# A three-column power, a floor on ScalarE and a later start of GpSimd's products in a conditioned quantized FFN

## Chip, cores and metric

One NeuronCore of one Trainium2 chip runs the kernel. The metric is device time of one launch in microseconds. Engines are named as in the profile: PE (TensorE matmul), PEld (its weight load), DVE (VectorE), ACT (ScalarE), POOL (GpSimd), SP (the queue that issues the DMAs).

## The reference

x has 128 batches of 32 tokens with 256 features: 4096 rows. Cut to what matters:

```python
q_emb = relu(cond @ W3 + b3)
h     = relu(((n * x + sum_tokens(x)) * q_emb[:, None, :]) @ W2 + b2)
s     = 127 / clip(max(abs(h)), 1e-5);   hq = round(h * s)
x1, x3 = split((hq / s) @ w13.T)               # 704 columns each
gated = square(relu(x1)) * x3
inner = gated * rsqrt(mean(gated * gated) + 1e-5) * norm_w
s2    = 127 / clip(max(abs(inner)), 1e-5); iq = round(inner * s2)
out   = x + (iq / s2) @ w2.T
```

## The kernel before

The rows are cut into 32 tiles of 128. Every engine has an instruction stream written by hand; a step s of each stream works on several tiles at once, and the semaphores named after a tile (`ss_ready`, `peak_ready`, ...) hold them together. Steps 4 to 23 are a hardware loop of four steps a round, in which the values waited for stand in registers and are worked out by the engine's sequencer; the steps before and after it are written out with constants. `done(engine, sem, t)` waits until tile t has passed that semaphore.

In step s, in this order:

- **PE**: the two up products of tile s (`up`, ps_x, L448), the product of the conditioned row of tile s+3 (`condition`, ps_h, L432), the transposes of hq of s+1 (L440) and of gq of s-2 (L457), the down product of s-3 (`down`, ps_out, L475). It runs `condition` only when POOL has finished zT of that tile.
- **ACT**: r and rr of s (relu and square of x1, L555 and L558), hq of s+2 (the rounded conditioned row, L538), xqT of s+1 (L542), gg of s (the square of the gated row, with its sum ss, L574), iqT of s-2 (L546).
- **DVE** (`live_step`): g of s (the gated row, L596), gq of s-1 (three instructions, L645 twice and L649; they need `powers`), the token sums of s+5 (`sum_tokens`, total, L635), hb of s+3 with its row maximum over 127, inv1 (`bias_max`, L622), then 127/max in two small instructions (`hidden_scale`, per_inv1 L628 and rec1 L630), the floor from ss (`gate_floor`, L606) and a wait until that floor is written, the result y of s-3 (`residual`, L661), and the row maximum of the weighted square (`gate_peak`, gg, L610, below called the peak).
- **POOL**: zT of s+4 in three instructions (`scale_x`: L354 the product, L357 total_q, L362 the sum), var of s (ss plus eps into `squares`, L380), `powers` of s (L390: the peak and the variance to the power -0.5), step2 (L392) and inv2 (L395), which undo the scale in `residual`.
- **SP**: loads x two ways, stores y.

The lines that set the order and that the change touches:

```python
def hidden_normed(t):                                  # ACT, t = s + 2
    done(act, rec1_ready, t)
    act.activation(hq[...], hb[...], ACT.Relu, scale=rec1[...])
...
gate_floor(s)                                          # DVE, live_step
done(dve, floor_ready, s)
residual(s.ahead(-DOWN_BEHIND))
gate_peak(s)
...
pool.tensor_tensor(powers[...], squares[...], minus_half[:], ALU.pow)
```

Of the kernel before, what the change touches and what calls it, by code (L numbers as in the profile page):

```python
# [37 lines left out]
P = 128  # L38
# [21 lines left out]
UNROLL = 4  # L60
# [3 lines left out]
def adaln_ffn_kernel(nc, x, x_turned, head, w_cond, b2, w13, w2, norm_w, out):  # L64
# [18 lines left out]
    with ExitStack() as ctx:  # L83
        def sb(name, shape, dt=F32):
            return ctx.enter_context(nc.sbuf_tensor(name, shape, dt))
# [4 lines left out]
        def sem(name):  # L90
            return ctx.enter_context(nc.semaphore(name))
# [14 lines left out]
        minus_half = sb("minus_half", [P, 2])  # L106
# [29 lines left out]
        y = sb("y", [P, 4, D])  # L136

        per_inv1 = sb("per_inv1", [P, 2])
        rec1 = sb("rec1", [P, 2])
        inv1 = sb("inv1", [P, UNROLL])  # L140
        ss = sb("ss", [P, 2])
        floor = sb("floor", [P, 2])

        squares = sb("squares", [P, 2, 2])
        powers = sb("powers", [P, 2, 2])
        step2 = sb("step2", [P, 2])
        inv2 = sb("inv2", [P, UNROLL])


# [57 lines left out]
        step2_ready = sem("step2_ready")  # L207
# [49 lines left out]

        def product_bank(t):
            return ps_x1[:, 0, :] if t.first_is(TILES - 3) else ps_h[:, :] if t.first_is(TILES - 2) else ps_out[:, :]

        def slot(t):
            return t.j if t.ahead(2).live else t.j + 2
# [62 lines left out]
        def _(pool):  # L325

            pool.memset(ident[:], 0.0).then_inc(pool_const, 1)
            for column, number in ((minus_half, -0.5), (eps_col, NORM_EPS)):
                pool.memset(column[:], number).then_inc(pool_const, 1)
            pool.wait_ge(pool_const, 3)  # L330
# [16 lines left out]
            def scale_x(t):  # L347

                batches = bass.ds(t.index * PER, PER)
                if t.first_is(1):  # L350
                    pool.wait_ge(qemb_ready, 2)
                x_loaded(pool, t)
                done(pool, h_ready, t.ahead(-2))
                pool.tensor_tensor(zT[:, t.j, :, :, :], xT[:, t.q, :, :, :], qemb_n[:, :, batches].unsqueeze(3).to_broadcast([P, KD, PER, N]),  # L354
                                   ALU.mult).then_inc(xq_ready, 1)
                done(pool, total_ready, t)
                pool.tensor_tensor(total_q[:, t.j, :, :], total[:, t.j, :, :], qemb[:, :, batches], ALU.mult).then_inc(total_q_ready, 1)  # L357
                done(pool, xq_ready, t.ahead(-1))
# [11 lines left out]
            def step(s):  # L370
                if s.ahead(SCALE_AHEAD).live:
                    scale_x(s.ahead(SCALE_AHEAD))
                if s.first_is(0):
                    pool.wait_ge(normw_loaded, 16)
                    pool.tensor_tensor(normw_squared[:], normw_rows[:], normw_rows[:], ALU.mult).then_inc(normw_squared_ready, 1)
                t = s
                if t.live:

                    done(pool, ss_ready, t)
                    pool.tensor_tensor(squares[:, t.j, 1:2], ss[:, t.j:t.j + 1], eps_col[:], ALU.add).then_inc(var_ready, 1)  # L380
                if s.first_is(0):
                    split_down(0, 2)
                if s.first_is(1):
                    split_down(2, 4)
                t = s
                if t.live:

                    done(pool, var_ready, t)
                    done(pool, peak_ready, t)
                    pool.tensor_tensor(powers[:, t.j, :], squares[:, t.j, :], minus_half[:], ALU.pow).then_inc(powers_ready, 1)  # L390
                    done(pool, powers_ready, t)
                    pool.tensor_tensor(step2[:, t.j:t.j + 1], squares[:, t.j, 0:1], powers[:, t.j, 0:1], ALU.mult).then_inc(step2_ready, 1)  # L392
                    done(pool, step2_ready, t)
# [117 lines left out]
        def _(act):  # L511
# [21 lines left out]

            def hidden_normed(t):

                done(act, rec1_ready, t)
                done(act, turn_h_ready, t.ahead(-2))
                act.activation(hq[:, t.j, :], hb[:, t.j, :], ACT.Relu, scale=rec1[:, t.j:t.j + 1]).then_inc(hq_ready, 1)  # L538

            def leave_turn_hidden(t):  # L540
                done(act, turn_h_ready, t)
# [7 lines left out]
            def step(s):  # L549
                t = s  # L550
                if t.live:

                    done(act, x1_ready, t)
                    done(act, hb_ready, t)
                    act.activation(r[:, t.j, :].rearrange("p (b n) -> p b n", b=2), ps_x1[:, :, 0:HB], ACT.Relu,  # L555
                                   scale=inv1[:, t.q:t.q + 1]).then_inc(r_ready, 1)
# [31 lines left out]
        def _(dve):  # L588
# [3 lines left out]
            def gate(t):  # L592

                done(dve, x3_ready, t)
                done(dve, rr_ready, t)
                dve.scalar_tensor_tensor(out=g[:, t.j, :].rearrange("p (b n) -> p b n", b=2), in0=ps_x3[:, :, 0:HB],  # L596
                                         scalar=inv1[:, t.q:t.q + 1], in1=rr[:, t.j, :].rearrange("p (b n) -> p b n", b=2),
                                         op0=ALU.mult, op1=ALU.mult).then_inc(g_ready, 1)

            def gate_floor(t):  # L600

                if t.first_is(0):
                    dve.wait_ge(normw_squared_ready, 1)
                done(dve, ss_ready, t)
                lowest = (QUANT_FLOOR / QMAX) ** 2
                dve.tensor_scalar(floor[:, t.j:t.j + 1], ss[:, t.j:t.j + 1], lowest, lowest * NORM_EPS, ALU.mult, ALU.add).then_inc(floor_ready, 1)  # L606

            def gate_peak(t):

                dve.tensor_tensor_reduce(out=gg[:, t.j, :], in0=gg[:, t.j, :], in1=normw_squared[:], scale=float(H) / QMAX ** 2,  # L610
                                         scalar=floor[:, t.j:t.j + 1], op0=ALU.mult, op1=ALU.max, accum_out=squares[:, t.j, 0:1]).then_inc(peak_ready, 1)

            def hidden_waits(t):

# [5 lines left out]
            def bias_max(t):  # L620

                dve.tensor_tensor_reduce(out=hb[:, t.j, :], in0=ps_h[:, 0:D], in1=b2_rows[:], scale=1.0 / QMAX, scalar=QUANT_FLOOR / QMAX,  # L622
                                         op0=ALU.add, op1=ALU.max, accum_out=inv1[:, t.q:t.q + 1]).then_inc(hb_ready, 1)

            def hidden_scale(t):
                col = slice(t.j, t.j + 1)
                done(dve, hb_ready, t)
                dve.reciprocal(per_inv1[:, col], inv1[:, t.q:t.q + 1]).then_inc(per_inv1_ready, 1)  # L628
                done(dve, per_inv1_ready, t)
                dve.tensor_scalar(rec1[:, col], per_inv1[:, col], QMAX, None, ALU.mult).then_inc(rec1_ready, 1)  # L630

            def sum_tokens(t):

# [54 lines left out]
            def live_step(s):  # L688
# [92 lines left out]
```

## Time and profile before

| | us |
|---|---|
| median of 3 runs | 191.1 (190.83 to 191.55) |
| the profiled execution | 190.88 |
| its span | 189.1 |
| what lies around the span | 1.78 |
| busy: PE, DVE, ACT, POOL | 177.6, 163.2, 132.5, 102.5 |

The granted clock is full in all 40 slices of the profile. A time in a row is us from the start of the span; in a timeline the first number is the start of an instruction, the second how long it took, and a bracket at the end gives the idle time ahead of it and what ended that. In the chain of waits a row is a piece of the work that ended last: its start, its length, the engine and the line.

### The profile page before, as it was taken

The page shows a single profiled execution, that of the slowest core. Times are in us where ns is not written, and L with a number is a line of the kernel's source. Part 1 is how long each engine was busy: PE and PEld are TensorE (multiplying, and loading weights), DVE is VectorE, ACT ScalarE, POOL GpSimd, SP SyncE. Part 2 cuts the span into 40 slices and gives each one's busy share as a digit, 9 for nine tenths or more (in the row PEclk, how much of TensorE's full clock was granted, in tenths as well). Part 3 has the DMA queues.
Part 4 walks back from the last instruction along what each step waited for, and adds up shares of the span by engine and source line. Part 5 has one row for each costly group of instructions (what it writes and reads, how often), then busy time and mean ns, then how long its engine had stood idle before and what let it go on. Part 6 is the DMA issues. An engine that isn't in the chain of part 4 may idle for free.

```text
span 189.1 us, 4219 instructions
## 1 busy us (share of the span) xinstructions
PE 177.6 (94%) x1142; PEld 159.1 (84%) x1142; DVE 163.2 (86%) x426; ACT 132.5 (70%) x235; POOL 102.5 (54%) x234
## 2 busy tenths in 40 slices
PE   7997966899999999999999999999999999999873
PEld 3665855899989989999889989999889999999762
DVE  2275699998999899998999999999999999998881
ACT  2485864787778877776777887776777788887930
POOL 1168787655455566655455466664555555644230
PEclk9999999999999999999999999999999999999999
DMA  5954201121222222222211122222222111123212
GB/s 160 348 163 180 71 12 46 33 85 56 90 63 70 57 83 83 83 83 83 80 59 59 56 80 83 83 83 83 83 82 65 52 58 50 56 65 111 84 31 83
DMA packets 14845, 15.77 MB, mean 83 GB/s; under 512 B 1649, under 2 KB 13810, under 8 KB 14834
## 3 DMA queue, kind: packets, MB, share of 16 engines
q1 hardware_dynamic: 14834, 15.64, 26.7%
q8 instruction: 5, 0.08, 0.2%
q14 instruction: 6, 0.05, 0.1%
HBM read 11.44 MB, written 4.19 MB: 83 GB/s over the span
## 4 chain that ended last, share of the span: by engine, by line
PE 73%; POOL 7%; DVE 6%; issue 4%; ACT 4%; DVEq 0%; POOLq 0%
PE ps_x L448 35%; PE ps_out L475 20%; PE ps_h L432 14%; PE ps_turn_g L457 2%; DVE g L596 2%; POOL zT L362 2%; POOL zT L354 1%; ACT rr L558 1%; ACT r L555 1%; ACT iqT L546 1%; DVE gq L645 1%; POOL w_lo L337 1%; DVE gg L610 1%; POOL powers L390 1%; PE ps_turn_h L440 1%
## 5 line engine op out<-in xcount | busy, mean ns | idle before, releaser
L448 PE MATMUL ps_x<-w_hi,xqT 128*128 128x352 f32 x256 | 83.8, 328 | 2.3 <-DVE g L596 1.7
L448 PE MATMUL ps_x<-w_lo,xqT 128*128 128x352 f32 x256 | 82.4, 323 | 0.0
L390 POOL TENSOR_TENSOR powers<-squares,minus_half 128x2 f32<-128x2 f32 x32 | 22.6, 705 | 55.3 <-DVE squares L610 55.3
L448 PEld LDWEIGHTS ps_x<-w_hi,xqT 128*128 128x128 f32 x256 | 48.1, 188 | 4.0 <-issue 2.2
L574 ACT ACTIVATE gg<-g 128x704 f32<-128x704 f32 x32 | 25.4, 794 | 33.5 <-DVE g L596 33.5
L448 PEld LDWEIGHTS ps_x<-w_lo,xqT 128*128 128x128 f32 x256 | 48.1, 188 | 0.1
L475 PE MATMUL ps_out<-w_hi,iqT 128*128 128x256 f32 x180 | 46.7, 295 | 0.9 <-ACT iqT L546 0.9
L432 PE MATMUL ps_h<-w2c_sb,zT 128*128 128x256 f32 x128 | 36.0, 405 | 2.7 <-POOL zT L362 2.6
L475 PE MATMUL ps_out<-w_lo,iqT 128*128 128x256 f32 x150 | 37.1, 281 | 0.0
L475 PEld LDWEIGHTS ps_out<-w_hi,iqT 128*128 128x128 f32 x180 | 33.9, 188 | 1.3 <-ACT iqT L546 1.1
L645 DVE SCALAR_TENSOR_TENSOR gq<-g,powers,normw_rows 128x512 int8<-128x512 f32 x64 | 33.7, 565 | 0.9 <-POOL powers L390 0.5
L596 DVE SCALAR_TENSOR_TENSOR g<-ps_x,inv,rr 128x704 f32<-128x704 f32 x32 | 30.3, 947 | 2.1 <-ACT rr L558 1.5
L610 DVE CUSTOM_DVE_ANT_0 gg<-gg,normw_squared,floor 128x704 f32<-128x704 f32 x32 | 31.7, 989 | 0.1
L432 PEld LDWEIGHTS ps_h<-w2c_sb,zT 128*128 128x128 f32 x128 | 22.4, 193 | 9.3 <-POOL zT L362 6.9
L475 PEld LDWEIGHTS ps_out<-w_lo,iqT 128*128 128x128 f32 x150 | 28.3, 189 | 0.0
L555 ACT ACTIVATE r<-ps_x,inv 128x704 f32<-128x704 f32 x32 | 27.0, 842 | 1.4 <-PE ps_x L448 1.4
L546 ACT ACTIVATE iqT<-ps_turn_g 128x768 fp32r<-128x768 int8 x32 | 25.4, 794 | 3.2 <-PE ps_turn_g L457 3.2
L354 POOL TENSOR_TENSOR zT<-xT,qemb_n 128x256 f32<-128x256 f32 x31 | 22.4, 723 | 7.7 <-ACT qemb_n L530 7.2
L558 ACT ACTIVATE rr<-r 128x704 f32<-128x704 f32 x32 | 25.3, 791 | 1.0
L362 POOL TENSOR_TENSOR zT<-zT,total_q 128x256 f32<-128x256 f32 x31 | 19.6, 631 | 4.5
L649 DVE SCALAR_TENSOR_TENSOR gq<-g,powers,normw_rows 128x128 int8<-128x128 f32 x32 | 20.9, 654 | 0.0
L661 DVE SCALAR_TENSOR_TENSOR y<-ps_out,inv,x_res 128x256 f32<-128x256 f32 x30 | 14.5, 484 | 7.4 <-DVE floor L606 4.8
(61 smaller groups left out, 185.2 us busy)
## 6 DMA issues: line engine op xcount, KB each, us to landing
x_res<-x SPq DMA_DIRECT2D x32, 128.0 KB, 2.1
out<-y SPq DMA_DIRECT2D x32, 128.0 KB, 1.7
xT<-x_turned SPq DMA_DIRECT2D x31, 128.0 KB, 2.1
w_raw<-w SPq DMA_DIRECT2D x4, 352.0 KB, 5.9
w_raw<-w SPq DMA_DIRECT2D x1, 768.0 KB, 4.5
normw_rows<-norm_w SPq DMA_DIRECT2D x1, 352.0 KB, 5.9
head_sb<-head SPq DMA_DIRECT2D x1, 321.0 KB, 2.9
w2c_sb<-w_cond SPq DMA_DIRECT2D x1, 256.0 KB, 4.4
```

The source lines that it names most:

```text
L354: pool.tensor_tensor(zT[:, t.j, :, :, :], xT[:, t.q, :, :, :], qemb_n[:, :, batches].unsqueeze(3).to_broadcast([P, KD, PER, N]), ALU.mult) ...
L390: pool.tensor_tensor(powers[:, t.j, :], squares[:, t.j, :], minus_half[:], ALU.pow).then_inc(powers_ready, 1)
L432: last = pe.matmul(ps_h[:, 0:D], zT[:, t.j, k, :, :].rearrange("p b n -> p (b n)"), w2c_sb[:, k, :], start=(k == 0), stop=(k == KD - 1))
L448: last = pe.matmul(ps[:, bank, 0:HB], xqT[:, t.j, k, :], w[:, part, bank, k, :], start=(n == 0), stop=(n == len(parts) - 1))
L475: last = pe.matmul(ps[:, 0:D], iqT[:, t.j, k, :], w[:, k, :], start=(n == 0), stop=(n == len(parts) - 1))
L546: act.activation(iqT[:, t.j, :, :].rearrange("p (k b) n -> p k b n", b=2), turn_g.bitcast(I8).rearrange("p (k n b) -> p k b n", k=TURNS, b ...
L555: act.activation(r[:, t.j, :].rearrange("p (b n) -> p b n", b=2), ps_x1[:, :, 0:HB], ACT.Relu, scale=inv1[:, t.q:t.q + 1]).then_inc(r_read ...
L558: act.activation(rr[:, t.j, :], r[:, t.j, :], ACT.Square).then_inc(rr_ready, 1)
L574: act.activation(gg[:, t.j, :], g[:, t.j, :], ACT.Square, scale=H ** -0.5, accum_out=ss[:, t.j:t.j + 1]).then_inc(ss_ready, 1)
L596: dve.scalar_tensor_tensor(out=g[:, t.j, :].rearrange("p (b n) -> p b n", b=2), in0=ps_x3[:, :, 0:HB], scalar=inv1[:, t.q:t.q + 1], in1=rr ...
L610: dve.tensor_tensor_reduce(out=gg[:, t.j, :], in0=gg[:, t.j, :], in1=normw_squared[:], scale=float(H) / QMAX ** 2, scalar=floor[:, t.j:t.j ...
L645: dve.scalar_tensor_tensor(out=out, in0=g[:, t.j, cols], scalar=powers[:, t.j, 0:1], in1=normw_rows[:, cols], op0=ALU.mult, op1=ALU.mult)
```

## The change

Three edits in one. **The scale of a conditioned row**: the row maximum inv1 now lies as a third column beside the peak and the variance in `squares` (four slots), POOL's power takes three columns with the exponents -0.5, -0.5 and -1, and `steps` multiplies the first and the third power by the peak and by 127 at once. So hq of s+2 takes its scale from `steps` of tile s-1, and DVE's reciprocal and product go, except for the first three tiles. **The floor** is worked out by ACT, right behind gg, in place of DVE. **POOL's first product** of tile s+4 waits, from tile 7 on, until DVE has written gq of tile s-1; DVE waits for the same semaphore of its own ahead of `residual`.

```diff
+        def scale_of(t):
+            return rec1[:, t.index:t.index + 1] if t.before(COND_AHEAD) else steps[:, (t.j + 1) % 2, 1:2]
+        def scale_known(engine, t):
+            if t.before(COND_AHEAD):
+                engine.wait_ge(rec1_ready, t.index + 1)
+            else:
+                done(engine, steps_ready, t.ahead(-COND_AHEAD))
...
-            for column, number in ((minus_half, -0.5), (eps_col, NORM_EPS)):
+            for columns, number in ((exponents[:, 0:2], -0.5), (exponents[:, 2:3], -1.0), (eps_col[:], NORM_EPS), (squares[:, :, 3:4], QMAX)):
...
+                if not t.before(SCALE_AHEAD + DOWN_BEHIND):
+                    done(pool, gq_ready, t.ahead(-SCALE_AHEAD - 1))
                 x_loaded(pool, t)
                 done(pool, h_ready, t.ahead(-2))
                 pool.tensor_tensor(zT[:, t.j, :, :, :], ...
...
-                    pool.tensor_tensor(powers[:, t.j, :], squares[:, t.j, :], minus_half[:], ALU.pow).then_inc(powers_ready, 1)
+                    pool.tensor_tensor(powers[:, t.j, :], squares[:, t.q, 0:3], exponents[:], ALU.pow).then_inc(powers_ready, 1)
                     done(pool, powers_ready, t)
-                    pool.tensor_tensor(step2[:, t.j:t.j + 1], squares[:, t.j, 0:1], powers[:, t.j, 0:1], ALU.mult).then_inc(step2_ready, 1)
+                    pool.tensor_tensor(steps[:, t.j, :], squares[:, t.q, bass.ds(0, 2, 3)], powers[:, t.j, bass.ds(0, 2, 2)], ALU.mult).then_inc(steps_ready, 1)
...
             def hidden_normed(t):
-                done(act, rec1_ready, t)
+                scale_known(act, t)
...
                     act.activation(gg[:, t.j, :], g[:, t.j, :], ACT.Square, scale=H ** -0.5, accum_out=ss[:, t.j:t.j + 1]).then_inc(ss_ready, 1)
+                    done(act, ss_ready, t)
+                    lowest = (QUANT_FLOOR / QMAX) ** 2
+                    act.activation(floor[:, t.j:t.j + 1], ss[:, t.j:t.j + 1], ACT.Copy, scale=lowest, bias=lowest * NORM_EPS).then_inc(floor_ready, 1)
...
-            def gate_floor(t):
+            def peak_waits(t):
-                done(dve, ss_ready, t)
-                lowest = (QUANT_FLOOR / QMAX) ** 2
-                dve.tensor_scalar(floor[:, t.j:t.j + 1], ss[:, t.j:t.j + 1], lowest, lowest * NORM_EPS, ALU.mult, ALU.add).then_inc(floor_ready, 1)
+                done(dve, floor_ready, t)
+                done(dve, gq_ready, t.ahead(-1))
...
                     bias_max(t)
-                    hidden_scale(t)
-                gate_floor(s)
-                done(dve, floor_ready, s)
+                peak_waits(s)
```

## Rows read from the trace of the kernel before

**Rows 1.** The page, part 1: busy time of each engine, share, instructions.

```profile
PE 177.6 (94%) x1142; PEld 159.1 (84%) x1142; DVE 163.2 (86%) x426; ACT 132.5 (70%) x235; POOL 102.5 (54%) x234
```

**Rows 2.** The chain that ended last, in order of time.

```profile
36.30 2.57 PE ps_x L448 x16
...
41.33 2.59 PE ps_x L448 x16
...
82.99 2.59 PE ps_x L448 x16
...
88.26 2.59 PE ps_x L448 x16
...
166.50 1.31 PE ps_x L448 x8
...
169.60 0.96 DVE g L596
...
172.17 0.75 ACT r L555
...
181.41 0.70 POOL powers L390
```

**Rows 3.** The timeline of PEld, the load ahead of `condition` in one lap.

```profile
85.44 0.73 PEld L432 LDWEIGHTS ps_h<-w2c_sb,zT 128*128 128x128 f32 x4 [0.15 <-POOL zT L362]
```

**Rows 4.** The timeline of DVE over the same lap.

```profile
82.85 1.04 DVE L645 SCALAR_TENSOR_TENSOR gq<-g,powers,normw_rows 128x512 int8<-128x512 f32 x2
83.81 0.75 DVE L649 SCALAR_TENSOR_TENSOR gq<-g,powers,normw_rows 128x128 int8<-128x128 f32 x1
84.48 0.41 DVE L635 TENSOR_REDUCE total<-xT 128x8 f32<-128x256 f32 x1
84.81 0.41 DVE L622 CUSTOM_DVE_ANT_0 hb<-ps_h,b_rows 128x256 f32<-128x256 f32 x1
...
86.08 0.48 DVE L661 SCALAR_TENSOR_TENSOR y<-ps_out,inv,x_res 128x256 f32<-128x256 f32 x1 [0.40 <-DVE floor L606]
86.48 0.94 DVE L610 CUSTOM_DVE_ANT_0 gg<-gg,normw_squared,floor 128x704 f32<-128x704 f32 x1
```

**Rows 5.** The timeline of POOL over the same lap and the start of the next.

```profile
83.80 0.62 POOL L354 TENSOR_TENSOR zT<-xT,qemb_n 128x256 f32<-128x256 f32 x1
...
84.77 0.62 POOL L362 TENSOR_TENSOR zT<-zT,total_q 128x256 f32<-128x256 f32 x1
...
87.57 0.70 POOL L390 TENSOR_TENSOR powers<-squares,minus_half 128x2 f32<-128x2 f32 x1 [2.03 <-DVE squares L610]
88.35 0.19 POOL L392 TENSOR_TENSOR step<-squares,powers 128x1 f32<-128x1 f32 x1
```

**Rows 6.** The timeline of ACT over the same lap.

```profile
82.95 0.80 ACT L574 ACTIVATE gg<-g 128x704 f32<-128x704 f32 x1 [1.08 <-DVE g L596]
83.65 0.18 ACT L574 ACTIVATION_READ_ACCUMULATOR gg<-g 128x1 f32 x1
...
86.00 0.49 ACT L538 ACTIVATE hq<-hb,rec 128x256 int8<-128x256 f32 x1
```

**Rows 7.** Who waited for whom over the span: us in total, times, longest us.

```profile
DVE y L661 <- DVE floor L606: 4.8, 15, 0.4
```

**Rows 8.** The timeline of DVE: a peak in step 0, L649 in the last laps.

```profile
22.16 1.57 DVE L610 CUSTOM_DVE_ANT_0 gg<-gg,normw_squared,floor 128x704 f32<-128x704 f32 x1
...
171.39 0.35 DVE L649 SCALAR_TENSOR_TENSOR gq<-g,powers,normw_rows 128x128 int8<-128x128 f32 x1
```

**Rows 9.** The timeline of POOL in step 0.

```profile
21.70 1.28 POOL L342 TENSOR_TENSOR w_lo<-w_raw,w_hi 128x512 fp32r<-128x512 f32 x1
```

**Rows 10.** The groups of instructions by form: busy us, mean ns.

```profile
L357 POOL TENSOR_TENSOR total_q<-total,qemb 128x8 f32<-128x8 f32 x31 | 7.6, 245 | 2.7 <-DVE total L635 2.7
```

**Rows 11.** The timeline of ACT in the last laps, after the last `condition`.

```profile
169.81 0.36 ACT L542 ACTIVATE xqT<-ps_turn_h 128x256 fp32r<-128x256 int8 x1
...
171.38 0.79 ACT L546 ACTIVATE iqT<-ps_turn_g 128x768 fp32r<-128x768 int8 x1
```

More of the change, by code:

```diff
@@ L105, in adaln_ffn_kernel @@
         normw_squared = sb("normw_squared", [P, H])
-        minus_half = sb("minus_half", [P, 2])
+        exponents = sb("exponents", [P, 3])
         eps_col = sb("eps_col", [P, 1])
@@ L138, in adaln_ffn_kernel @@
         per_inv1 = sb("per_inv1", [P, 2])
-        rec1 = sb("rec1", [P, 2])
-        inv1 = sb("inv1", [P, UNROLL])
+        rec1 = sb("rec1", [P, COND_AHEAD])
         ss = sb("ss", [P, 2])
         floor = sb("floor", [P, 2])
-        squares = sb("squares", [P, 2, 2])
-        powers = sb("powers", [P, 2, 2])
-        step2 = sb("step2", [P, 2])
+        squares = sb("squares", [P, UNROLL, 4])
+        powers = sb("powers", [P, 2, 3])
+        steps = sb("steps", [P, 2, 2])
         inv2 = sb("inv2", [P, UNROLL])
@@ L206, in adaln_ffn_kernel @@
         powers_ready = sem("powers_ready")
-        step2_ready = sem("step2_ready")
+        steps_ready = sem("steps_ready")
         inv2_ready = sem("inv2_ready")
@@ L259, in product_bank, with inv1_of @@
             return ps_x1[:, 0, :] if t.first_is(TILES - 3) else ps_h[:, :] if t.first_is(TILES - 2) else ps_out[:, :]
+        def inv1_of(t):
+            return squares[:, (t.q - COND_AHEAD) % UNROLL, 2:3]
+        def scale_of(t):
[5 more added lines that the diff above has]
+                done(engine, steps_ready, t.ahead(-COND_AHEAD))
         def slot(t):
@@ L327, in _ @@
             pool.memset(ident[:], 0.0).then_inc(pool_const, 1)
-            for column, number in ((minus_half, -0.5), (eps_col, NORM_EPS)):
-                pool.memset(column[:], number).then_inc(pool_const, 1)
-            pool.wait_ge(pool_const, 3)
+            for columns, number in ((exponents[:, 0:2], -0.5), (exponents[:, 2:3], -1.0), (eps_col[:], NORM_EPS), (squares[:, :, 3:4], QMAX)):
+                pool.memset(columns, number).then_inc(pool_const, 1)
+            pool.wait_ge(pool_const, 5)
             pool.affine_select(out=ident[:], in_=ident[:], compare_op=ALU.not_equal, fill=1.0, base=0,
@@ L379, in step @@
                     done(pool, ss_ready, t)
-                    pool.tensor_tensor(squares[:, t.j, 1:2], ss[:, t.j:t.j + 1], eps_col[:], ALU.add).then_inc(var_ready, 1)
+                    pool.tensor_tensor(squares[:, t.q, 1:2], ss[:, t.j:t.j + 1], eps_col[:], ALU.add).then_inc(var_ready, 1)
                 if s.first_is(0):
@@ L389, in step @@
                     done(pool, peak_ready, t)
-                    pool.tensor_tensor(powers[:, t.j, :], squares[:, t.j, :], minus_half[:], ALU.pow).then_inc(powers_ready, 1)
+                    pool.tensor_tensor(powers[:, t.j, :], squares[:, t.q, 0:3], exponents[:], ALU.pow).then_inc(powers_ready, 1)
                     done(pool, powers_ready, t)
-                    pool.tensor_tensor(step2[:, t.j:t.j + 1], squares[:, t.j, 0:1], powers[:, t.j, 0:1], ALU.mult).then_inc(step2_ready, 1)
-                    done(pool, step2_ready, t)
+                    pool.tensor_tensor(steps[:, t.j, :], squares[:, t.q, bass.ds(0, 2, 3)], powers[:, t.j, bass.ds(0, 2, 2)], ALU.mult).then_inc(steps_ready, 1)
+                    done(pool, steps_ready, t)
                     done(pool, y_ready, t.ahead(-UNROLL))
-                    pool.tensor_tensor(inv2[:, t.q:t.q + 1], step2[:, t.j:t.j + 1], powers[:, t.j, 1:2], ALU.mult).then_inc(inv2_ready, 1)
+                    pool.tensor_tensor(inv2[:, t.q:t.q + 1], steps[:, t.j, 0:1], powers[:, t.j, 1:2], ALU.mult).then_inc(inv2_ready, 1)
                 if s.first_is(1):
@@ L534, in hidden_normed @@
             def hidden_normed(t):
-                done(act, rec1_ready, t)
+                scale_known(act, t)
                 done(act, turn_h_ready, t.ahead(-2))
-                act.activation(hq[:, t.j, :], hb[:, t.j, :], ACT.Relu, scale=rec1[:, t.j:t.j + 1]).then_inc(hq_ready, 1)
+                act.activation(hq[:, t.j, :], hb[:, t.j, :], ACT.Relu, scale=scale_of(t)).then_inc(hq_ready, 1)
             def leave_turn_hidden(t):
@@ L555, in step @@
                     act.activation(r[:, t.j, :].rearrange("p (b n) -> p b n", b=2), ps_x1[:, :, 0:HB], ACT.Relu,
-                                   scale=inv1[:, t.q:t.q + 1]).then_inc(r_ready, 1)
+                                   scale=inv1_of(t)).then_inc(r_ready, 1)
                     done(act, r_ready, t)
@@ L596, in gate @@
                 dve.scalar_tensor_tensor(out=g[:, t.j, :].rearrange("p (b n) -> p b n", b=2), in0=ps_x3[:, :, 0:HB],
-                                         scalar=inv1[:, t.q:t.q + 1], in1=rr[:, t.j, :].rearrange("p (b n) -> p b n", b=2),
+                                         scalar=inv1_of(t), in1=rr[:, t.j, :].rearrange("p (b n) -> p b n", b=2),
                                          op0=ALU.mult, op1=ALU.mult).then_inc(g_ready, 1)
-            def gate_floor(t):
+            def peak_waits(t):
                 if t.first_is(0):
                     dve.wait_ge(normw_squared_ready, 1)
-                done(dve, ss_ready, t)
-                lowest = (QUANT_FLOOR / QMAX) ** 2
-                dve.tensor_scalar(floor[:, t.j:t.j + 1], ss[:, t.j:t.j + 1], lowest, lowest * NORM_EPS, ALU.mult, ALU.add).then_inc(floor_ready, 1)
+                done(dve, floor_ready, t)
+                done(dve, gq_ready, t.ahead(-1))
             def gate_peak(t):
                 dve.tensor_tensor_reduce(out=gg[:, t.j, :], in0=gg[:, t.j, :], in1=normw_squared[:], scale=float(H) / QMAX ** 2,
-                                         scalar=floor[:, t.j:t.j + 1], op0=ALU.mult, op1=ALU.max, accum_out=squares[:, t.j, 0:1]).then_inc(peak_ready, 1)
+                                         scalar=floor[:, t.j:t.j + 1], op0=ALU.mult, op1=ALU.max, accum_out=squares[:, t.q, 0:1]).then_inc(peak_ready, 1)
             def hidden_waits(t):
@@ L622, in bias_max @@
                 dve.tensor_tensor_reduce(out=hb[:, t.j, :], in0=ps_h[:, 0:D], in1=b2_rows[:], scale=1.0 / QMAX, scalar=QUANT_FLOOR / QMAX,
-                                         op0=ALU.add, op1=ALU.max, accum_out=inv1[:, t.q:t.q + 1]).then_inc(hb_ready, 1)
+                                         op0=ALU.add, op1=ALU.max, accum_out=inv1_of(t)).then_inc(hb_ready, 1)
             def hidden_scale(t):
-                col = slice(t.j, t.j + 1)
+                col = slice(t.index, t.index + 1)
                 done(dve, hb_ready, t)
-                dve.reciprocal(per_inv1[:, col], inv1[:, t.q:t.q + 1]).then_inc(per_inv1_ready, 1)
+                dve.reciprocal(per_inv1[:, t.j:t.j + 1], inv1_of(t)).then_inc(per_inv1_ready, 1)
                 done(dve, per_inv1_ready, t)
-                dve.tensor_scalar(rec1[:, col], per_inv1[:, col], QMAX, None, ALU.mult).then_inc(rec1_ready, 1)
+                dve.tensor_scalar(rec1[:, col], per_inv1[:, t.j:t.j + 1], QMAX, None, ALU.mult).then_inc(rec1_ready, 1)
             def sum_tokens(t):
```

## The prediction, made before the changed kernel ran

> **What bounds the kernel now.** I read the busy shares first, then the chain of waits, then the timelines of one lap. The page names PE the busiest engine and DVE the next [rows 1]. In the chain, one tile is one lap from ps_x to ps_x: from 36.30 to 166.50 there are 25 laps, 130.20 us together, 5.21 each. PE's own work is the first of them, 41.33 - 36.30 = 5.03; the lap of 82.99 takes 5.27 [rows 2]. So all that the main stage can give back is 130.2 - 25 x 5.05 = 3.9 us.
>
> What makes a lap longer is seen at the load ahead of `condition`: it idles 0.15 us for POOL's sum L362 [rows 3], which ends at 84.77 + 0.62 = 85.39 [rows 5]. So zT is in time if it is written 85.39 - 0.15 - 82.99 = 2.25 us after the lap's start in the chain. POOL is late because DVE is: POOL idles 2.03 us for the peak ahead of the power [rows 5], and DVE's lap from 82.85 on is packed, but for the 0.40 ahead of y [rows 4]. DVE is the bound of the loop, PE the floor under it. Two things swell DVE's lap: the small instructions from the end of hb (85.22) to y (86.08), 0.86 with the wait, and L649, 0.75 while POOL's L354 runs [rows 4, 5] against 0.35 without POOL [rows 8].
>
> **The change, part by part.**
>
> *Off DVE.* Reciprocal, product and floor leave the 0.86; L649 falls from 0.75 to 0.35. DVE's lap comes to about 5.27 - 0.86 - 0.40 + 0.26 (the power, below) = 4.3, well under 5.05. DVE is no bound any more, and g can start as early as ACT lets it: 169.60 - 166.50 = 3.10 after the lap's start, gq written at 171.39 + 0.35 - 166.50 = 5.24 [rows 2, 8]; I take 5.35 in the loop, where the sequencer works out the values waited for.
>
> *The power.* Two columns take 0.70, one product of a column 0.19 [rows 5]: 0.255 a column, so three take 0.96. Bounds: 0.70, if columns are handled in pairs or more; 1.06, in proportion to the columns. By the rows an ordinary column is nearly free (8 columns in 0.245 [rows 10]), but the power's are not, so 0.96 is nearest. The Trainium skill, GPSIMD Engine Reference, section 3.1, gives some 2.6 cycles per element of a two-input instruction; worked out from that page a third column is an estimate of 2 or 3 ns, the power stays at 0.70, and the total below falls by 0.26; the page's figure is for an addition. The steps' second column I cost at nothing, as 8 columns against one are 0.05 [rows 5, 10]. Two more memsets lie ahead of POOL's first product, which waits for ACT's scaled embedding; without that cover they cost at most a small instruction's 0.19 each [rows 5].
>
> *The floor on ACT.* The nearest row is the read of the sum, 0.18 [rows 6]; it starts some 0.03 behind it, so 0.21 (bounds 0.15 and 0.30). In the main stage ACT idles 1.08 ahead of gg [rows 6], which covers it. After the last `condition` the cover is gone: iqT starts at 171.38 and ends at 172.17 [rows 11], and r follows at 172.17 on the chain [rows 2]. The floors of tiles 29 and 30 lie there: 2 x 0.21 = 0.42. That of tile 31 takes the place of DVE's.
>
> *DVE's own wait for gq.* Behind it stand y and the peak. gq is written before total and hb run, and their 0.67 [rows 4] hides the wait and its register work; without that cover it would cost y what the floor costs it now, 0.24 a lap [rows 7]. SP issues nothing new.
>
> *hq's scale.* This is a new wait. Today hq runs at 86.00 [rows 6], 1.57 ahead of the power of tile s-1 at 87.57 [rows 5]; now it needs that power and the steps behind it. Behind hq on ACT are xqT, for which PE's next up product waits, gg and the new floor, and the floor frees the peak that feeds the next power. This is a ring of one tile a lap: hq 0.40 and xqT 0.27 (0.49 and 0.36 less the 0.09 by which ACT's next starts early), gg to its sum's end 0.88, floor 0.21, waking DVE 0.24 (what y lost to the wait for the floor, 4.8 us over the 20 laps of the loop [rows 7]), y 0.40, peak to power 1.09, power 0.96, steps 0.27, waking ACT 0.08 [rows 4, 5, 6, 11]: 4.80. It fits into 5.05 if nothing holds the peak up.
>
> *The later products.* POOL's three wait for gq. Waking up and the register work cost 0.25, again by the y row [rows 7] (bounds 0.08 and 0.5); from L354's start to L362's it is 0.97, L362 takes 0.62 [rows 5]: zT at 1.85 after gq, which is 5.35 + 1.85 = 7.20 after the lap's start, and wanted at 5.05 + 2.25 = 7.30. In time. But they now lie beside the peak: total starts 0.08 before gq's end, hb and y follow at 0.33 each, the peak 0.40 later [rows 4], so 0.98 after gq and 1.92 at its end, over L362 (1.22 to 1.85). And the two exclude each other: beside POOL's 1.28 us the peak took 1.57 in place of 0.94 [rows 4, 8, 9], that is, it stood until POOL's instruction was through. The Trainium skill has that as a rule: in SBUF — State Buffer, section Who interferes with whom, a DVE instruction with two SBUF inputs and a GpSimd instruction that reads SBUF hold a shared port in turn, whoever starts first, and the other blocks entirely. By that rule the change moves the collision from L649 to the peak and the lap keeps its length; without it the first rival's sum holds. The trace agrees (1.57).
>
> If the peak is first, L362 starts when the peak has read, about 1.85, and zT is there at 2.4, 7.75 after the lap's start. With w lost per lap, 7.75 = (5.05 + w) + 2.25 + w, so w = 0.23, a lap of 5.28. If L362 is first (the ring brings the peak late), the peak stands until 1.8, some 0.4, and the ring is 4.80 + 0.4 = 5.20. Either way a wait on POOL takes the place of the one removed. I take 5.23: 25 laps give 130.75, 0.55 more than now.
>
> *The end.* 0.42 for the floors, 0.26 for the power of tile 31, which is on the chain at 181.41 [rows 2]: 0.68. The first steps I leave as they are: the wait of the products begins at tile 7, DVE's savings there are taken up by the longer power.
>
> **Sum.** 0.55 + 0.68 = +1.2 on the profiled execution's 190.88, 192.1. The median of the runs is 0.2 above that execution: 192.3.
>
> **The rivals.**
>
> 1. *No collision, faster.* POOL wakes within 0.1 and L362 slips in ahead of the peak, or under y, and the third column is nearly free, so that the ring has 0.26 to spare. Then PE is the bound: 25 x (5.21 - 5.06) = -3.7, with the end +0.5: 191.1 - 3.2 = 187.9. For it: 7.20 against 7.30, and DVE's and the ring's sums under 5.05. Against: L362 and the peak overlap by 0.6 of their time. It decides if the two are apart by more than 0.2.
> 2. *POOL falls behind, much slower.* If the register work behind the new wait is 0.5, L354 runs from 0.5 to 1.12 behind gq, the peak comes between it and L357 and reads until about 1.9, and L357, the gap and L362 need 0.95 more: zT at 2.85, w = 0.45, a lap of 5.50. In 20 laps of the loop that is 5.8, with the end 191.1 + 6.5 = 197.6. For it: y has lost up to 0.40 to such work [rows 7]. Against: the mean is 0.24.
> 3. *Nothing to measure.* DVE's gain and the new waits cancel: the lap stays at 5.21 and the end's cost is halved by the earlier y: 191.4.
>
> **How the numbers follow.** A measurement of this kernel tells 0.5%, 0.96 us, from no change. The forecast (collision, 191 to 194) has 0.52, rival 1 0.27, rival 2 0.07, rival 3 0.14. The forecast's bounds: the power at 0.70 or 1.06 moves it by -0.3 or +1.5 (the ring and the end), the waking by -0.8 or more than +2. Slower by over 0.5%: 0.37 of the forecast, 0.07 of rival 2, 0.01 of rival 3: 0.45. Faster: 0.26 of rival 1, 0.02 of the others: 0.28. Same: 0.27. The range from 187.7 to 194.7 takes in rival 1, the forecast and rival 3 and leaves out rival 2 and the far ends.
>
> **What would show it.** In the changed profile L649 should take 0.35, the power 0.96, the floor on ACT 0.18; DVE should idle ahead of g. Right: the peak longer than 0.94 in many laps, or L362 longer than 0.62, hq waiting for `steps`, laps near 5.23, the ACT queue of the last three laps longer by 0.2 each. Wrong: laps of 5.05 with PE never idle (rival 1), or L357 standing behind the peak in laps of 5.5 (rival 2). What would make it wrong most easily is the order of L362 and the peak, which turns on tenths of a microsecond.

## The result, and the profile after

The changed kernel takes 192.0 us (median of nine runs, 191.78 to 193.8), the kernel before 191.1; the ratio is 1.0061, with a 95% interval of 1.0034 to 1.0087. The forecast was 192.3, slower. Of F alone and of the kernel with six own scales (both below) one run each was in the chip's slower state, and medians and ratios leave it out.

The profiled execution is one of the longest, 193.73 us, with a span of 191.9 and a mean granted clock of 0.973; the nine runs show 0.973 to 0.991, and the five at 0.990 or 0.991 take 191.78 to 192.0. Its trace is therefore read by stages. I cut each span at the first up product of tile 4 and at that of tile 29, which leaves 25 laps in the middle. The busy time by windows, the kernel before, then the changed one (the columns behind the window are its length, the busy time of each engine, the granted clock, the DMA share and GB/s):

```profile
0.00:36.14 36.14, 29.83 (x137) 21.73 (x137) 24.04 (x62) 21.33 (x38) 21.07 (x43) 1.00 0.40 132
36.14:166.34 130.20, 130.11 (x878) 120.89 (x876) 122.97 (x325) 97.97 (x176) 74.83 (x176) 1.00 0.24 72
166.34:189.10 22.76, 17.61 (x133) 16.46 (x131) 16.21 (x41) 13.21 (x23) 6.59 (x17) 1.00 0.23 71
```

```profile
0.00:37.59 37.59, 31.71 (x136) 24.30 (x137) 23.14 (x54) 22.10 (x41) 22.26 (x45) 0.91 0.39 127
37.59:167.54 129.95, 128.90 (x878) 120.85 (x877) 108.19 (x251) 102.43 (x201) 89.87 (x175) 1.00 0.24 72
167.54:191.90 24.36, 18.95 (x133) 17.96 (x131) 14.97 (x33) 13.98 (x27) 6.16 (x16) 0.93 0.21 66
```

In the middle DVE gives up 14.8 us of work and the stage gets only 0.25 shorter, while POOL is busy for 15 us more. The start is longer by 1.45 and the end by 1.60, both at a granted clock under 1.00.

**The middle.** Groups of the changed kernel's page, among them those in which POOL's time grows (in the columns: busy time, mean ns of one, idle time before them):

```profile
L628 DVE CUSTOM_DVE_ANT_0 gg<-gg,normw_squared,floor 128x704 f32<-128x704 f32 x32 | 36.4, 1137 | 0.2
...
L406 POOL TENSOR_TENSOR powers<-squares,exponents 128x3 f32<-128x3 f32 x32 | 27.7, 865 | 10.6 <-DVE squares L628 8.3
...
L378 POOL TENSOR_TENSOR zT<-zT,total_q 128x256 f32<-128x256 f32 x31 | 26.4, 850 | 4.5
...
L396 POOL TENSOR_TENSOR squares<-ss,eps_col 128x1 f32<-128x1 f32 x32 | 15.3, 478 | 5.7 <-ACT gg L590 5.7
```

The peak (L628) takes 1137 ns on average against 0.94 us in [rows 4], POOL's sum into zT (L378) 850 ns against 0.62 in [rows 5], and var (L396) 478 ns against 199 in the kernel before. Over the span the busy times of these groups in the two kernels give POOL 6.8 us more for the sum, 8.9 for var and 5.1 for the power; its first product and inv2 give back 5.5. In the timeline of the changed kernel two neighbouring laps, and one of the last, which stands outside the loop:

```profile
79.25 0.34 DVE L668 SCALAR_TENSOR_TENSOR gq<-g,powers,normw_rows 128x128 int8<-128x128 f32 x1
...
79.77 0.62 POOL L370 TENSOR_TENSOR zT<-xT,qemb_n 128x256 f32<-128x256 f32 x1 [0.66 <-DVE gq L668]
...
80.70 0.62 POOL L378 TENSOR_TENSOR zT<-zT,total_q 128x256 f32<-128x256 f32 x1
80.74 1.32 DVE L628 CUSTOM_DVE_ANT_0 gg<-gg,normw_squared,floor 128x704 f32<-128x704 f32 x1
81.27 0.84 POOL L396 TENSOR_TENSOR squares<-ss,eps_col 128x1 f32<-128x1 f32 x1
...
84.63 0.35 DVE L668 SCALAR_TENSOR_TENSOR gq<-g,powers,normw_rows 128x128 int8<-128x128 f32 x1
...
85.34 0.62 POOL L370 TENSOR_TENSOR zT<-xT,qemb_n 128x256 f32<-128x256 f32 x1 [1.72 <-DVE gq L668]
...
85.97 0.94 DVE L628 CUSTOM_DVE_ANT_0 gg<-gg,normw_squared,floor 128x704 f32<-128x704 f32 x1
...
86.27 1.12 POOL L378 TENSOR_TENSOR zT<-zT,total_q 128x256 f32<-128x256 f32 x1
...
87.44 0.73 PEld L448 LDWEIGHTS ps_h<-w2c_sb,zT 128*128 128x128 f32 x4 [0.37 <-POOL zT L378]
...
152.21 0.35 DVE L668 SCALAR_TENSOR_TENSOR gq<-g,powers,normw_rows 128x128 int8<-128x128 f32 x1
...
152.64 0.62 POOL L370 TENSOR_TENSOR zT<-xT,qemb_n 128x256 f32<-128x256 f32 x1 [1.20 <-DVE gq L668]
...
153.54 1.38 DVE L628 CUSTOM_DVE_ANT_0 gg<-gg,normw_squared,floor 128x704 f32<-128x704 f32 x1
153.56 0.62 POOL L378 TENSOR_TENSOR zT<-zT,total_q 128x256 f32<-128x256 f32 x1
```

The two instructions hold each other up. At 80.70 the sum is first, the peak takes 1.32, PE waits for nothing: a lap of 5.04. Var then stands for the rest of the peak (81.27 to 82.11; the peak ends at 82.06), which costs little, as the power waits for the peak anyway. At 85.97 the peak is first, the sum takes 1.12, PE's load waits 0.37 for it: a lap of 5.39. A lead of 0.02 is not enough for the peak: at 153.54 it starts ahead of the sum and is still the one that stands. One of 0.05 is (44.26 against 44.31): there the sum takes 1.36, in the lap of 5.65.

A lap made longer leaves the next rounding (L668) earlier in its lap: it ends 0.02 after the lap's start at 79.57, and 0.37 after that at 84.61. Behind the early one the sum starts after 1.11 and the peak after 1.15; behind the late one the peak after 0.99 and the sum after 1.29. So the laps alternate. Of the 25 laps 14 take 5.04, nine 5.37 to 5.40, two others 5.26 and 5.65; the mean is 5.20. How long POOL takes from the rounding's end to its own start goes by the step of the loop's round: 0.18 in two steps (79.59 to 79.77), 0.33 and 0.37 in the others (84.98 to 85.34). In the last laps, outside the loop, it is 0.08 (152.56 to 152.64), and in the first three of these the sum gets through unhindered and the lap takes 5.04. In the fourth the peak comes 0.14 ahead of the sum, and the lap takes 5.26.

**The start.** The timeline of the kernel before, then of the changed one, from the quantized row of tile 3 (the first whose scale now comes from POOL) to the next up product:

```profile
21.68 0.49 ACT L538 ACTIVATE hq<-hb,rec 128x256 int8<-128x256 f32 x1
...
22.50 0.43 PE L448 MATMUL ps_x<-w_hi,xqT 128*128 128x352 f32 x1
```

```profile
24.77 0.19 POOL L408 TENSOR_TENSOR steps<-squares,powers 128x2 f32<-128x2 f32 x1
25.00 0.51 ACT L554 ACTIVATE hq<-hb,steps 128x256 int8<-128x256 f32 x1 [3.10 <-POOL steps L408]
25.42 0.36 ACT L558 ACTIVATE xqT<-ps_turn_h 128x256 fp32r<-128x256 int8 x1
...
25.83 0.66 PE L464 MATMUL ps_x<-w_hi,xqT 128*128 128x352 f32 x1 [3.52 <-ACT xqT L558]
26.29 0.49 PE L464 MATMUL ps_x<-w_lo,xqT 128*128 128x352 f32 x1
```

ACT stands 3.10 for the steps of tile 0, the copy of tile 2's turned row is behind it, PE idles 3.52, and the up products that follow take 0.49 each where they take 0.32 at full clock.

**The end.** The turn of tile 30 in the timeline before, then the floor, the copy behind it and the same turn in the changed kernel:

```profile
180.35 0.33 PE L457 MATMUL ps_turn_g<-ident,gq 128*128 128x128 f16 x3 [1.33 <-DVE gq L649]
```

```profile
177.18 0.20 ACT L593 ACTIVATE floor<-ss 128x1 f32<-128x1 f32 x1
...
177.29 0.80 ACT L562 ACTIVATE iqT<-ps_turn_g 128x768 fp32r<-128x768 int8 x1
...
182.04 0.36 PE L473 MATMUL ps_turn_g<-ident,gq 128*128 128x128 f16 x3 [1.82 <-DVE gq L668]
```

The two floors make PE's idle time 0.49 longer; behind it the granted clock is down, so the stage has 1.3 more PE busy time (18.95 against 17.61).

### The profile page after: what moved, and what is told of

Its sections match the earlier page's. It is cut to its first block, busy times and chain, and to the rows that moved or that the text cites. A ratio compares the mean times of both kernels' runs of the same rounds, so it can differ in the third digit from the quotient of the medians.

```text
span 191.9 us, 4197 instructions
## 1 busy us (share of the span) xinstructions
PE 179.6 (94%) x1142; PEld 163.1 (85%) x1142; DVE 146.3 (76%) x336; ACT 138.5 (72%) x267; POOL 118.3 (62%) x236
## 4 chain that ended last, share of the span: by engine, by line
PE 58%; POOL 13%; DVE 8%; issue 7%; ACT 6%; POOLq 1%; DVEq 0%
PE ps_x L464 24%; PE ps_out L491 15%; PE ps_h L448 14%; POOL zT L378 8%; DVE gq L664 4%; PE ps_turn_g L473 2%; ACT r L571 2%; ACT rr L574 2%; DVE gq L668 2%; DVE g L615 2%; POOL total_q L373 1%; POOL zT L370 1%; PE ps_x L491 1%; ACT iqT L562 1%; ACT gg L590 1%
## 5 line engine op out<-in xcount | busy, mean ns | idle before, releaser
L464 PE MATMUL ps_x<-w_lo,xqT 128*128 128x352 f32 x256 | 83.9, 328 | 0.0
L615 DVE SCALAR_TENSOR_TENSOR g<-ps_x,squares,rr 128x704 f32<-128x704 f32 x32 | 30.4, 950 | 25.5 <-ACT rr L574 23.5
L370 POOL TENSOR_TENSOR zT<-xT,qemb_n 128x256 f32<-128x256 f32 x31 | 19.9, 642 | 36.0 <-DVE gq L668 28.9
L628 DVE CUSTOM_DVE_ANT_0 gg<-gg,normw_squared,floor 128x704 f32<-128x704 f32 x32 | 36.4, 1137 | 0.2
L406 POOL TENSOR_TENSOR powers<-squares,exponents 128x3 f32<-128x3 f32 x32 | 27.7, 865 | 10.6 <-DVE squares L628 8.3
L554 ACT ACTIVATE hq<-hb,steps 128x256 int8<-128x256 f32 x29 | 14.8, 509 | 25.9 <-POOL steps L408 25.9
L664 DVE SCALAR_TENSOR_TENSOR gq<-g,powers,normw_rows 128x512 int8<-128x512 f32 x64 | 32.4, 548 | 0.8 <-POOL powers L406 0.8
L571 ACT ACTIVATE r<-ps_x,squares 128x704 f32<-128x704 f32 x32 | 27.2, 849 | 6.7 <-PE ps_x L464 6.4
L378 POOL TENSOR_TENSOR zT<-zT,total_q 128x256 f32<-128x256 f32 x31 | 26.4, 850 | 4.5
L396 POOL TENSOR_TENSOR squares<-ss,eps_col 128x1 f32<-128x1 f32 x32 | 15.3, 478 | 5.7 <-ACT gg L590 5.7
```

The costliest lines, as they stand in the source:

```text
L406: pool.tensor_tensor(powers[:, t.j, :], squares[:, t.q, 0:3], exponents[:], ALU.pow).then_inc(powers_ready, 1)
L464: last = pe.matmul(ps[:, bank, 0:HB], xqT[:, t.j, k, :], w[:, part, bank, k, :], start=(n == 0), stop=(n == len(parts) - 1))
L664: dve.scalar_tensor_tensor(out=out, in0=g[:, t.j, cols], scalar=powers[:, t.j, 0:1], in1=normw_rows[:, cols], op0=ALU.mult, op1=ALU.mult)
```

## The experiments

My theory after the result: the late products meet the peak, the start waits for the steps, and the end pays for floors and power. The change has three parts: **S**, the scale from POOL's power; **F**, the floor on ACT; **W**, POOL's wait. Runs with one or two of them, stages as above (the end by the span rounded to 0.1, so up to 0.05 off), each against the kernel before:

| kernel | parts | to tile 4 | 25 laps | tile 29 to end (clock) | median us | ratio (95%) |
|---|---|---|---|---|---|---|
| before | none | 36.14 | 130.20 | 22.76 (1.00) | 191.1 | 1 |
| e5_wait_alone | W | 36.43 | 126.13 | 22.74 (0.99) | 187.67 | 0.981 (0.9779 to 0.984) |
| e8_floor_alone | F | 36.27 | 128.18 | 24.35 (0.93) | 189.71 | 0.9936 (0.9905 to 0.9967) |
| e10_scale_alone | S | 37.00 | 129.41 | 23.19 (1.00) | 191.74 | 1.0021 (1.001 to 1.0032) |
| e4_scale_on_dve | F, W | 36.14 | 126.00 | 23.26 (1.00) | 187.22 | 0.9818 (0.9782 to 0.9854) |
| e2_no_gq_wait | S, F | 36.94 | 126.10 | 23.46 (1.00) | 188.51 | 0.9862 (0.9836 to 0.9887) |
| e3_floor_on_dve | S, W | 37.22 | 128.15 | 22.93 (0.97) | 189.86 | 0.993 (0.9909 to 0.9952) |
| changed | S, F, W | 37.59 | 129.95 | 24.36 (0.93) | 192.0 | 1.0061 (1.0034 to 1.0087) |

**Without W.**

```diff
-                if not t.before(SCALE_AHEAD + DOWN_BEHIND):
-                    done(pool, gq_ready, t.ahead(-SCALE_AHEAD - 1))
```

> POOL's products no longer wait for gq; the rest stays as changed. My theory (the wait moves the collision of the shared port from L649 to the peak, and the products come late for PE in every second lap): L649 (now L668) goes back to 0.70, the peak to 0.94, the sum of zT to 0.62, laps come to 5.05 to 5.12 and the stretch from tile 4 to tile 29 to 127.3 (126.3 to 128.5) in place of 129.95; the time falls by some 2.5 to 189.4. Rival (the wait is a gain, as it spares DVE 0.35 a lap): the stretch is 130 or longer and the time 192 or more.

The first of the 25 laps takes 5.14, all others 5.04, 126.10 in all, just under the range expected; in the timeline of this run the sum is over 0.42 before the peak begins:

```profile
83.08 0.62 POOL L375 TENSOR_TENSOR zT<-zT,total_q 128x256 f32<-128x256 f32 x1
...
84.12 0.94 DVE L625 CUSTOM_DVE_ANT_0 gg<-gg,normw_squared,floor 128x704 f32<-128x704 f32 x1
```

**Without F.** The floor is DVE's instruction again, ahead of the wait in `peak_waits`.

```diff
+                dve.tensor_scalar(floor[:, t.j:t.j + 1], ss[:, t.j:t.j + 1], lowest, lowest * NORM_EPS, ALU.mult, ALU.add).then_inc(floor_ready, 1)
```

> The floor goes back to DVE, the rest as changed. My theory (the floor costs only in the last laps, 0.21 each for tiles 29 and 30): g of tile 31 starts 0.4 to 0.5 earlier behind its up product (3.35 in place of 3.84), the main stage stays at 130 within 0.5, the time falls by 0.4 to 191.6. Rival (the floor on ACT is what brings DVE under PE's lap): the main stage grows by 20 laps of 0.2, 4 us, to 134, and the time to 195.

The end came out as expected, the middle did not: it got 1.8 shorter. With the floor back, y stands up to 0.4 for it, the peak comes at 1.5 to 1.9 after the lap's start and the sum is first in all laps but the last. The peak still stands for it in the loop (it takes 1.13 to 1.30), so the laps do not come down to PE's 5.04: they take 5.03 to 5.20 there.

**Without S.**

```diff
-   pool.tensor_tensor(powers[:, t.j, :], squares[:, t.q, 0:3], exponents[:], ALU.pow)
+   pool.tensor_tensor(powers[:, t.j, 0:2], squares[:, t.q, 0:2], exponents[:, 0:2], ALU.pow)
...
+                    hidden_scale(t)
```

> DVE keeps the reciprocal and the product of every tile and the power has two columns again; the floor stays on ACT and the products wait for gq. My theory (hq's new wait for the steps costs the start 1.4 us and a clock, and brings the peak on a ring; without it the peak comes 0.3 later than L362 and waits for it, which costs DVE 0.5 that it has): the start is back at 36.2, hq waits for nothing, the laps are 5.05 to 5.12, the stretch from tile 4 to tile 29 is 126.5 to 128.5, the time some 188.8. Rival (taking the two small instructions off DVE is the gain of the change): the stretch grows to 131 or more and the time stays at 191 to 193 though the start is repaired.

Laps of 5.04, a start of 36.14. The peak takes 0.94 in every lap of the loop, so it does not wait for the sum, though that had been expected. DVE's own wait for gq, which this kernel has and W alone has not, costs nothing that shows: 126.00 against 126.13. But this run also takes the power's third column and the new ring away, so it does not tell the meeting from the ring. The next two runs do.

**The peak with one operand.**

```diff
-                dve.tensor_tensor_reduce(out=gg[:, t.j, :], in0=gg[:, t.j, :], in1=normw_squared[:], ...
+                dve.tensor_reduce(squares[:, t.q, 0:1], gg[:, t.j, :], AX.X, ALU.max).then_inc(peak_ready, 1)
```

> The changed kernel, with the peak as a plain maximum over one 704-wide operand: it leaves out the squared norm weights, the factor and the floor in the peak. My theory: the laps of 5.38 come from the two-operand peak of DVE and POOL's sum into zT holding each other up; with one operand the sum takes 0.62 in every lap, all laps are 5.04, and the stretch from tile 4 to tile 29 is 126.0 to 126.5 in place of 129.95; the start stays late (37.6). Time 187.5 to 188.5 us. Rival: it is not the second operand; any DVE instruction beside POOL's sum stretches it, and the laps go on alternating, 129.5 to 130.5 for the stretch, 191.5 to 192 us in all.

187.02 us, ratio 0.978 (0.9739 to 0.9821); 35.15 to tile 4, 126.08 in the middle. The two still overlap in time, and neither is held up:

```profile
86.97 0.87 DVE L628 TENSOR_REDUCE squares<-gg 128x1 f32<-128x704 f32 x1
87.25 0.62 POOL L378 TENSOR_TENSOR zT<-zT,total_q 128x256 f32<-128x256 f32 x1
```

The run also drops the row that the peak writes, but that is not the cause: in the changed kernel hb (85.22, 0.41) and y (85.57, 0.48) write whole rows, read one wide operand from PSUM (PE's output, the tiles named ps) and one from SBUF, and lie beside POOL's product (85.34, 0.62) without either side getting longer. So it is the second SBUF operand. The Trainium skill, SBUF — State Buffer, section Who interferes with whom, says that a DVE instruction with at most one SBUF input does not contend with GpSimd outside the two-port modes, and that `tensor_reduce` on trn2 never does; the trace agrees (0.87 and 0.62 side by side). The start was a miss: it is shorter too. There the peak of tile 0 takes 0.88 in place of 1.74 beside POOL's work, hq waits 2.24 for the steps in place of 3.10, PE idles 2.64 in place of 3.52, and the granted clock stays at 1.00. So part of the start's loss is the same meeting, and the clock behind it.

**The peak behind the sum.** Nothing is left out; a small instruction carries the wait.

```diff
+                    done(dve, zT_ready, s.ahead(SCALE_AHEAD))
+                    dve.tensor_scalar(per_inv1[:, s.j:s.j + 1], ss[:, s.j:s.j + 1], 1.0, 0.0, ALU.mult, ALU.add)
                 gate_peak(s)
```

> The changed kernel; ahead of the peak DVE waits for POOL's sum into zT of the same lap (a small instruction of some 0.14 us carries the wait), so the two never meet. My theory has two limits that the changed kernel cannot meet together. Behind the sum the peak starts 2.2 to 2.3 us after the lap's first up product, and from the peak's start to the end of the turned hidden row it is 1.1 (peak), 0.86 (power), 0.20 (steps) and about 1.1 (quantized row, turn, copy): 3.1 to 3.2, which with the 7.3 us from one g to the peak behind the sum makes a ring of 10.5 over two laps. So the laps are 5.15 to 5.35, the stretch from tile 4 to tile 29 is 129 to 133 us in place of 129.95, the weight loads of up wait for the turned hidden row, and nothing is gained: 191 to 194.5 us. Rival (the meeting alone costs the time): all laps 5.04, a stretch of 126 to 126.5 and 187.5 to 188.5 us.

194.1 us, ratio 1.0148 (1.0132 to 1.0164); 131.53 in the middle, laps 5.14 to 5.50. One lap of it, begun by an up product at 89.91; the next begins at 95.19:

```profile
91.37 0.62 POOL L378 TENSOR_TENSOR zT<-zT,total_q 128x256 f32<-128x256 f32 x1
...
92.09 0.94 DVE L628 CUSTOM_DVE_ANT_0 gg<-gg,normw_squared,floor 128x704 f32<-128x704 f32 x1
...
93.18 0.86 POOL L406 TENSOR_TENSOR powers<-squares,exponents 128x3 f32<-128x3 f32 x1 [1.05 <-DVE squares L628]
...
94.77 0.37 ACT L558 ACTIVATE xqT<-ps_turn_h 128x256 fp32r<-128x256 int8 x1
```

From the peak's start to the end of the copy it is 95.14 - 92.09 = 3.05, and up begins 0.05 later. So with S a peak that is not held up must start within 5.04 - 3.10 = 1.94 of the lap's start. The kernel of the next run bears the 3.10 out where its peak is later than that: peaks at 2.06, 2.14 and 2.12 ask for laps of 5.16, 5.24 and 5.22, and three laps in a row take 5.16, 5.25 and 5.22. The theory that the meeting alone costs the time falls: S sets a latest time for the peak, W puts the sum where an early peak lies.

**S alone.** The kernel of "without F" with the two lines of W taken out as well.

> The kernel before with one edit: the scale of a conditioned row comes from POOL's power of three columns. The floor stays on DVE, POOL's products do not wait for the rounding. My theory: y's wait for the floor and the rounding's slow last instruction put the peak at 2.1 to 2.3 us after the lap's first up product, against 1.71 in the run without the wait but with the floor on ACT, and the way from the peak through the power to the turned hidden row (3.1 to 3.2) then ends after the next up should start: laps of 5.1 to 5.3, 127.5 to 132 for the stretch from tile 4 to tile 29; start 37.2 to 37.6 as in the changed kernel; end 22.9. Time 189.5 to 193.5 us. Rival (only the waiting products lose the main stage's gain): all laps 5.04 as in the run without the wait, 126.1 for the stretch, 188 us in all.

No gain at all. The sum is early (1.3 to 1.6), but the peak starts at 1.8 to 2.3, and most laps are 5.14 to 5.37.

**W alone,** two lines on the kernel before.

```diff
+                if not t.before(SCALE_AHEAD + DOWN_BEHIND):
+                    done(pool, gq_ready, t.ahead(-SCALE_AHEAD - 1))
```

> The kernel before with one edit: POOL's products of a tile wait for the rounding in full operation. The scale stays on DVE, the power keeps two columns, the floor stays on DVE. My theory: the wait takes the products off the rounding's last instruction (0.75 to 0.35 on DVE), while the two small instructions of the scale and y's wait for the floor still hold the peak back behind the sum into zT, so the two do not meet. From the first up product of tile 4 to that of tile 29 about 127.5 us in place of 130.20, start 36.1 and end 22.8 as before: 188.5 us in all. Rival (the wait costs what it saves, since zT comes 0.6 us later in a lap): the stretch stays at 129.5 to 131 and the time at 190.5 to 192. The scale itself being what lost the main stage's gain, this run and the one with the scale on DVE should agree within 1.5 us in that stretch.

This is the version to keep: 187.67 us, faster than both kernels. The rounding's last instruction falls to 0.35, DVE's lap fits, and the peak begins when the sum ends, as in the lap shown, or up to 0.2 before, and is not held up (0.94):

```profile
83.57 0.62 POOL L364 TENSOR_TENSOR zT<-zT,total_q 128x256 f32<-128x256 f32 x1
...
84.19 0.94 DVE L612 CUSTOM_DVE_ANT_0 gg<-gg,normw_squared,floor 128x704 f32<-128x704 f32 x1
```

25 laps take 126.13, 5.045 each: PE is the bound, and F beside W finds nothing left to gain there.

**F alone,** the changed kernel's lines for the floor on the kernel before.

> The kernel before with one edit: the floor is worked out by ACT instead of DVE. No wait of POOL for the rounding, the scale on DVE, two columns in the power. My theory: DVE loses 0.14 and y's waits of up to 0.4 for the floor, and the peak comes earlier in a lap; POOL's products start as before, so the sum into zT is over before the peak begins and they do not meet: the stretch from tile 4 to tile 29 falls to 126 to 128 from 130.20; the end is longer by 0.5 (two floors of 0.2 and their starts). Time 188 to 189.5 us. Rival: the peak meets the sum, as in the changed kernel: the stretch is 129.5 to 130.5, the time 191 to 192.

The middle, 128.18, and the time, 189.71, lie just above the ranges expected. The rounding's last instruction still takes 0.70 to 0.76, DVE is busy for 121.28 of the 128.18, and the laps settle at 5.11 to 5.24: DVE is the likely bound here, but no run separates it.

**The start.** Two runs keep DVE's reciprocal for more of the first tiles, with 4, then 6:

```diff
+OWN_SCALES = 6
...
-            return rec1[:, t.index:t.index + 1] if t.before(COND_AHEAD) else steps[...]
+            return rec1[:, t.index:t.index + 1] if t.before(OWN_SCALES) else steps[...]
...
+                    if t.before(OWN_SCALES):
+                        hidden_scale(t)
```

> Tile 3 too takes its scale from DVE's reciprocal, as tiles 0 to 2 do. My theory (the start loses because hq of tile 3 waits 3.1 us for POOL's steps of tile 0, and PE idles and then runs at the slower of its two clocks): the first up product of tile 4 starts at 36.2 in place of 37.6, hq of tile 3 doesn't wait, the granted clock stays full there, the time falls by 1.0 to 2.0 to about 190.6. Rival (the longer power and POOL's queue set the start): it starts at 37.3 or later and the time stays at 192.0.

194.05 us, ratio 1.0134 (1.0091 to 1.0177), and tile 4 at 39.32: the wait of up to 3.3 moved one tile on.

> The changed kernel, with the scales of tiles 3, 4 and 5 also worked out by DVE's reciprocal and product, as before; from tile 6 on they come from POOL's power. My theory: the start's loss is the scale of tiles 3 and 4 waiting for POOL's steps of the first tiles while the rings are not yet filled; with three more tiles on DVE the first up product of tile 4 starts at 36.1 to 36.6 in place of 37.59, no lap before it is longer than before, and the profile's time falls by 1.0 to 1.5: 190.5 to 191 us. Rival: the wait moves on once more, to tile 6's scale, with a lap of 7 us or more there: 192 to 194 us.

191.79 us, ratio 1.0039 (1.0015 to 1.0063). The wait of hq for the steps is 1.1 at most, and in this run the clock is full in every stage:

```profile
0.00:36.81 36.81, 29.09 (x136) 21.30 (x137) 24.20 (x60) 22.29 (x43) 22.69 (x45) 1.00 0.40 130
36.81:166.44 129.63, 128.92 (x877) 121.01 (x876) 108.81 (x251) 101.81 (x199) 90.91 (x176) 1.00 0.24 72
166.44:189.90 23.46, 17.60 (x133) 16.46 (x131) 14.89 (x33) 13.97 (x27) 6.16 (x16) 1.00 0.23 68
```

Only half of the start's loss came back (36.81 against 37.59 and 36.14), and the median is 0.2 below the changed kernel's, less than expected. Of the 0.67 that is left, 0.23 lies ahead of tile 0's first up product (11.54 against 11.31), which starts anywhere from 11.21 to 11.54 in these kernels. What the rest is no run separates; two powers with a third column (0.87 and 1.05) lie on the chain there. As the profiled clocks differ, so does what the start is worth: the kernels with S whose start ran at a clock of 0.95 reach tile 4 at 36.94 to 37.22.

## Why the prediction was right, and where it was not

- **The instructions.** L649's successor takes 0.35, as foreseen. The floor is 0.20 for 0.18. The power is 0.865, 0.16 for the third column, between the 0.26 taken and the estimate of 2 to 3 ns worked out from the Trainium skill, GPSIMD Engine Reference, section 3.1; the measured 0.16 decides.
- **The meeting.** Right in kind: the peak and the sum exclude each other, POOL's wait replaces the one removed. A detail is off: the peak stands until some 0.2 before POOL's instruction ends (82.06 - 0.94 = 81.12 against 81.32), and so it was in rows 8 and 9 (22.79 against 22.98), not until it is through. The order was put as an either-or, 5.28 or 5.20; the chip shows both in turn, 5.39 and 5.04. That the mean of 5.20 lies near the 5.23 taken is luck, as both orders were mis-sized, in opposite directions. The stretch is 129.95 for 130.75: 0.25 won, not 0.55 lost.
- **The waking** of POOL, taken as 0.25, is 0.18 to 0.37 in the loop, 0.27 on average, and 0.08 outside it. The first rival's condition (waking within 0.1) holds in four of the last laps; three of them are 5.04, in the fourth the peak is first and it takes 5.26.
- **hq's ring.** It was said to fit if nothing holds up the peak. That condition carries the result: in the runs with S and a late peak the way from the peak to up sets the lap. With the sum first the ring was put at 5.20; with the power at its measured 0.86 that is 5.10, and the laps are 5.04. Which of its terms is still too large no run shows.
- **The end.** +0.68 forecast; 23.46 - 22.76 = 0.70 at full clock. F with W adds 0.50 for the 0.42 of the floors, and the third column's 0.16 stands for the 0.26 of the power. S with W adds 0.17 (at a clock of 0.97) but S alone 0.43, so the parts add up only roughly. The profiled execution adds 0.9 for the clock.
- **The step that failed** is "the first steps I leave as they are". hq's new wait was worked out as a steady ring only; in the first lap with that wait the steps of tile 0 come 3.1 late, in part because the peak of tile 0 stands for POOL's work (1.74 for 0.94), PE idles and its clock drops. It cost 1.45 in the profiled run, and 0.8 to 1.1 in the four starts at a clock of 0.95.
- **The sum** came close by luck, as two misses cancel: the middle 0.8 better, the start about 0.9 worse. With a start of 37.0, 129.95 and 23.3 to 23.5 the span would be 190.3 to 190.5, an estimate for a run at the clock of the median; the span there is 190.2 by the median's 192.0 less the 1.83 outside the profiled span. The range took in the first rival's 187.9 as well, so the time alone would have settled little.

## What to carry to other kernels

Price a new wait also in the first laps, before its ring is filled, and with what stands behind it in the queue. Three edits that each free the bound engine can exclude one another: here one sets a latest time for an instruction and another puts a rival for its operands at that time, so try each alone and in pairs before keeping all. When the engine below the bound is near (PE at 5.04 against a lap of 5.21), the smallest edit that clears the gap is enough.

## What I had not expected of the hardware

- PE's idle time alone does not settle its clock: after 1.8 us without work ahead of tile 30's turn the granted clock fell to its lower level (0.5 of full) for some time in the changed kernel and in the run of F alone, whose last stages show 0.93, and not in the runs without W, without S and with six own scales (1.00). After the 3.5 us in the start it fell in each of the five profiled runs that had them.
- The same wait costs POOL 0.18 to 0.37 us in the loop, by the step of the round, and 0.08 in the straight code behind it.
- When the sum ends, the peak that it held up goes on, and POOL's next instruction, a single column, stands until the peak is through: 0.84 for 0.19.
- A third column of exponents costs 0.16 us, nearly as much as a whole small product (0.19).
